# Weights split inside the first attention, and the first experts' outputs scattered into token order

## The chip, the cores and the metric

The kernel runs on one core of one Trainium2 chip. The metric is the device time of one execution in microseconds (us). The kernel before was run three times: 1630.93 us median, 1628.58 to 1631.85.

## The reference, cut to what matters

Two transformer layers, each with cross attention to a short context and then a mixture of experts. There are 4096 tokens (16 batches of 256) of 256 features, and 77 context rows per batch.

```
x = x + xattn0(layernorm(x), ctx)      # 16 heads of 16, q and k normalised per head
x = x + moe0(layernorm(x))             # 8 experts, top 2, hidden 512, silu(gate) * up
x = x + xattn1(layernorm(x), ctx)      # one head of 256; out = (x + attended) @ Wo.T + bo
x = x + moe1(layernorm(x))             # 32 experts, top 4, hidden 128, and a shared expert
```

In moe0 each token goes to its two best experts, with weights from a softmax over its two logits: `out[token] += weight * expert(x[token])`.

## The kernel before, in words

The program is a sequence of phases. In each, the five engines run their own lists of instructions, and a barrier of all engines stands between two phases.

**First projections** (`qkv_phase`). They leave transposed queries and keys and the values in SBUF.

**First attention** (`attention0_phase`, lines 470 to 789). It works in units: 32 tiles of 128 tokens with two groups of 8 heads each give 64 units. Step u of each engine's list handles parts of several units (a software pipeline; `T_RAW` to `T_R` are the offsets). SyncE loads at the start what later phases need, last among it the first experts' gate and up weights w13 (8 MB, L546). ScalarE's step copies the transposed probabilities (L670), takes the exponentials (L675) and copies attention outputs (L682, L689, L696). VectorE's step takes maxima and differences (L615, L620), adds the residual (L649), normalises (L138, L143, L153) and finds the top experts (L656 to L467). GpSimd prepares the masked keys (L583), copies queries (L592), adds a bias to x (L599) and inverts roots (L116, L118). TensorE's step is scores, transposes of probabilities, products with the values, and the output projection and router products of older tiles.

**First routing** (`route0_phase`, L1113). VectorE sorts the tokens by expert (`Router.vector`, L877): one-hots of the chosen experts (L889, L894), counts from TensorE (L848, L849), a chain of small dependent operations (L904 to L939, each behind a wait for the one before through `link`), and then 64 pairs of one-hot tiles (L946, L948; ring of 8) which TensorE multiplies (L856) into a table that says which token sits in which slot. At the end come the two routing weights (L1146 to L1151, with ScalarE's exponential L1163) and the token numbers (L958). TensorE's list also holds the folding of the second attention's weights (`fold_keys` L1003 and L1008, `fold_values` L1018 to L1024), then twelve products for its keys (`keys`, L1049), and then, one after each eight pairs, eight products for its values (`values`, L1061 a bias row by a matmul with one row, L1064 the products; one PSUM bank, so that each waits for ScalarE's copy L1079 of the last). In the same phase `Split` parts w13 in two, a rounded part and the rest, in 16 pieces of 1024 columns: ScalarE rounds into w13_low (L1099), GpSimd subtracts (L1110), ScalarE rounds w13 in place (L1104). ScalarE does one piece per event, before its copy for keys or values. SyncE loads the down weights w2 (L974).

**First experts** (`moe0_phase`, L1182). 72 slot tiles of 128 tokens, each of one expert. GpSimd gathers the rows of a tile from DRAM (L1216, four tiles ahead), TensorE transposes them (L1303), multiplies with both parts of w13 (L1317, three products for each block), transposes (L1327) and multiplies with w2 (L1338). VectorE copies the result out of PSUM (L1283) into one of two buffers and SyncE stores it (L1229) in slot order to y0 in DRAM.

**Second attention** (`attention1_phase`, L1342). One step per tile of 128 tokens. SyncE loads x1 (L1404), GpSimd gathers each token's two expert rows from y0 (L1434, two indirect DMAs for a tile) behind its root inversions (L116, L118) for the two layer norms. VectorE sums x1 and the two rows by their weights (L1460, L1469). ScalarE issues the load of the next experts' weights gu (8 MB, L1519) in steps 4 to 11. Then come the second routing (`route1_phase`, the same `Router`), the second experts and the last sum.

## Time and profile before

| | |
|---|---|
| median of three runs | 1630.93 us |
| profiled execution, its own time | 1629.62 us |
| its span, first to last instruction | 1627.7 us |
| mean granted TensorE clock | 0.901 of full speed |
| TensorE matmul busy | 1402.5 us (86%) |
| VectorE busy | 851.2 us (52%) |
| ScalarE busy | 523.0 us (32%) |
| GpSimd busy | 649.0 us (40%) |
| DMA moved | 161.43 MB, 99 GB/s over the span |

Times of instructions are counted from the start of the span. PE is TensorE's matmuls, PEld its weight loads, DVE VectorE, ACT ScalarE, POOL GpSimd, SP SyncE. An fp32 matmul stands in the trace as two records. An engine's busy share of the whole span says little about what one stage waits for, so the stages are read one by one, and a record in brackets at a row's end says how long the engine stood idle before it and what ended that.

### The profile page before, as it was taken

Reading aid. Unit: us, or ns where it says so; the run is one execution under the profiler, and the core shown is the slowest. Engines: PE = TensorE matmul, PEld = TensorE weight load, DVE = VectorE, ACT = ScalarE, POOL = GpSimd, SP = SyncE. Lnnn points to the kernel's source line nnn. Section 1 sums busy time; section 2 is a strip of 40 time slices with the busy share of each in tenths; the row PEclk is TensorE's granted clock in tenths of the full one; section 3 lists DMA queues with packets and bytes.
Section 4 is the critical chain, followed back from the end, with each engine's and each line's share of the span. In section 5 each row is a group of like instructions: output and inputs, shape, how many; then the busy total and the mean of one; then the engine's idle time right before and its main releaser. Section 6 shows DMA issues by size and latency. Waiting matters only on the chain. (4 is left out here: it accounts for less than half of the span.)

```text
span 1627.7 us, 28769 instructions
## 1 busy us (share of the span) xinstructions
PE 1402.5 (86%) x7582; PEld 1063.3 (65%) x7583; DVE 851.2 (52%) x2251; ACT 523.0 (32%) x1082; POOL 649.0 (40%) x809
## 2 busy tenths in 40 slices
PE   7968999997779999999994677778699999989960
PEld 4646777774338888888883566634478888854540
DVE  4855888876832323332233677689713333325543
ACT  1454555554513222222221222322033333311100
POOL 1222444333512111111104666333265555517776
PEclk9988999997559999999997778889789999989985
DMA  2216111111003111111114744211165555755553
GB/s 85 60 48 279 53 55 48 58 52 49 27 4 107 52 52 50 50 49 51 52 39 156 263 125 126 90 57 37 39 229 163 161 163 160 142 135 167 166 152 116
DMA packets 106241, 161.43 MB, mean 99 GB/s; under 512 B 16067, under 2 KB 86340, under 8 KB 103878
## 3 DMA queue, kind: packets, MB, share of 16 engines
q1 hardware_dynamic: 81654, 92.84, 16.8%
q0 software_dynamic: 20352, 55.60, 13.1%
q10 hardware_dynamic: 4176, 12.27, 2.2%
q8 instruction: 28, 0.46, 0.1%
q14 instruction: 31, 0.25, 0.1%
HBM read 107.70 MB, written 52.96 MB: 99 GB/s over the span
## 5 line engine op out<-in xcount | busy, mean ns | idle before, releaser
L1860 POOL DMA_INDIRECT m_xg<-t_xn,token x160 | 151.3, 945 | 102.9 <-PE psum L1952 68.4
L1964 PE MATMUL psum<-gu,m_xT 128*128 x640 | 154.6, 385 | 0.0
L2024 POOL DMA_INDIRECT su_yg<-t_y,slot x128 | 123.4, 964 | 69.7 <-issue 34.4
L1216 POOL DMA_INDIRECT m_xg<-t_xn,token x54 | 51.3, 950 | 242.1 <-PE psum L1303 206.1
L1338 PE MATMUL psum<-w,m_hT 128*128 x576 | 136.3, 380 | 0.8 <-ACT m_hT L1257 0.8
L1276 DVE TENSOR_TENSOR m_h<-psum,m_h 128x512 f32<-128x512 f32 x72 | 49.8, 692 | 163.6 <-ACT m_h L1251 163.6
L1964 PEld LDWEIGHTS psum<-gu,m_xT 128*128 128x128 f32 x640 | 117.7, 194 | 13.2
L1317 PE MATMUL psum<-w,m_xT_high 128*128 x288 | 120.6, 419 | 0.0
L1923 DVE TENSOR_TENSOR m_h<-psum,m_sg 128x256 f32<-128x256 f32 x80 | 33.9, 424 | 161.4 <-ACT m_sg L1902 161.4
L1317 PE MATMUL psum<-w_low,m_xT_high 128*128 x288 | 114.1, 396 | 0.0
L1317 PE MATMUL psum<-w,m_xT_low 128*128 x288 | 114.0, 396 | 0.0
L1338 PEld LDWEIGHTS psum<-w,m_hT 128*128 128x128 f32 x576 | 103.8, 190 | 12.4 <-issue 1.2
L670 ACT ACTIVATE at_prT<-psum 77x1024 f32<-77x1024 f32 x64 | 65.3, 1021 | 101.9 <-PE psum L724 101.9
L713 PE MATMUL psum<-at_kblk,at_q_s 128*128 128x308 f32 x256 | 82.2, 445 | 14.8 <-POOL at_q_s L592 9.1
L1251 ACT ACTIVATE m_h<-psum 128x512 f32<-128x512 f32 x72 | 43.0, 597 | 152.6 <-PE psum L1317 152.6
L1434 POOL DMA_INDIRECT at_yg<-t_y,slot x64 | 65.0, 1016 | 54.5 <-POOLq L96 38.9
L1985 PE MATMUL psum<-dn,m_hT 128*128 x320 | 82.8, 383 | 2.8 <-DVE m_y L1931 2.5
L1257 ACT ACTIVATE m_hT<-psum 128x512 f32<-128x512 f32 x72 | 43.3, 602 | 114.0 <-PE psum L1338 114.0
L1645 PE MATMUL psum<-xn4T,sg_w 128*128 128x512 f32 x128 | 66.9, 649 | 13.2 <-DMA sd_w<-in_sd 8.6
L1655 PE MATMUL psum<-sd_w,sh_h 128*128 128x256 f32 x256 | 68.4, 414 | 8.2 <-DVE su_kept L1710 8.2
L946 DVE TENSOR_SCALAR r_at_lo<-iota,r_lo 128x128 f16<-128x128 f16 x192 | 63.2, 329 | 17.8 <-PE psum L856 17.8
L1895 ACT ACTIVATE m_xT<-psum 128x512 f32<-128x512 f32 x80 | 47.8, 597 | 74.9 <-PE psum L1952 74.8
(277 smaller groups left out, 3080.1 us busy)
## 6 DMA issues: line engine op xcount, KB each, us to landing
t_y<-m_y SPq DMA_DIRECT2D x80, 256.0 KB, 2.2
w<-in_w SPq DMA_DIRECT2D x8, 1024.0 KB
t_x<-at_x SPq DMA_DIRECT2D x64, 128.0 KB, 1.9
gu<-in_gu ACTq DMA_DIRECT2D x8, 1024.0 KB
t_y<-top_v SPq DMA_DIRECT2D x36, 128.0 KB, 1.7
t_y<-top_i SPq DMA_DIRECT2D x36, 128.0 KB, 1.7
w<-in_x SPq DMA_DIRECT2D x16, 256.0 KB, 2.7
at_x_in<-in_x SPq DMA_DIRECT2D x32, 128.0 KB, 2.1
```

The costliest lines, as they stand in the source:

```text
L670: act.activation(prT[p][0:LK, :].rearrange("p (a k) -> p a k", a=2), ps_tp[0:LK, :, :], ACT.Copy)\
L713: last = pe.matmul(ps_s[:, a, 0:HW], q_s[p][:, gr * P:(gr + 1) * P], kblk[b.mod(2)][:, (2 * gr + a) * HW:(2 * gr + a + 1) * HW], start=Tru ...
L946: dve.tensor_scalar(self.at_lo[i][:, :], g.iota16[:, 0:P], self.lo[:, bass.ds(c.n, 1)], None, ALU.is_equal)
L1317: last = pe.matmul(ps_gu[p][:, half, :], x[p][:, tile], w[:, at], start=(c == 0 and w is w13_high and x is xT_high), stop=(c == DC - 1 and ...
L1338: last = pe.matmul(ps_y[:, 0:D], hT[:, c * P:(c + 1) * P], g.w2[:, bass.ds(ex * (MC * D) + c * D, D)], start=(c == 0), stop=(c == MC - 1))
L1434: pool.indirect_dma_start(out=yg[k][p][:, :], out_offset=None, in_=g.y0, in_offset=bass.IndirectOffsetOnAxis(ap=g.slot[:, at:at + 1], axis ...
L1645: last = pe.matmul(ps[:, :], w[:, d * MS + m * P:d * MS + (m + 1) * P], g.xn4T[:, bass.ds(block.n * 512 + (d * NTOK + self.t0 * P), 512)], ...
L1655: last = pe.matmul(self.ps_y[:, 0:D], self.h[4 * t.div(4).mod(2) + m][:, q * P:(q + 1) * P], g.sd_w[:, m * D:(m + 1) * D], start=(m == 0), ...
L1860: pool.indirect_dma_start(out=xg[p][:, k * D:(k + 1) * D], out_offset=None, in_=g.xn4, in_offset=bass.IndirectOffsetOnAxis(ap=g.token[:, a ...
L1964: last = pe.matmul(ps_gu[p][:, k * 2 * M1:(k + 1) * 2 * M1], xT[p][:, at:at + P], g.gu[:, bass.ds(ex[k] * (DC * 2 * M1) + c * 2 * M1, 2 * ...
L1985: last = pe.matmul(ps_y[p][:, k * D:(k + 1) * D], hT[j.mod(HELD)][:, k * P:(k + 1) * P], g.dn[:, bass.ds(ex[k] * D, D)], start=True, stop= ...
L2024: pool.indirect_dma_start(out=yg[p][k][:, :], out_offset=None, in_=g.y1, in_offset=bass.IndirectOffsetOnAxis(ap=g.slot[:, at:at + 1], axis ...
```

## The change

1. The split of w13 leaves the routing phase. In the first attention, ScalarE and GpSimd do 64 pieces of 256 columns, one in each step from step 8 on: ScalarE rounds a piece into one of four buffers (`T_HIGH`), GpSimd subtracts (`T_LOW`), and ScalarE issues a DMA of the rest to DRAM and rounds w13 in place (`T_ROUND`). The routing phase loads the rest (8 MB) into w13_low.
2. In the routing phase TensorE does the counts first, then the folding, then opens the table; the twelve key products and eight value products follow one after each three pairs. The value products have no bias matmul any more: SyncE writes the bias as a 78th row of v1, and the second attention multiplies with 78 rows (a row of ones under the probabilities). The routing weights are taken before the counts arrive, in both routing phases.
3. The router keeps a table for each of a token's two choices, and VectorE works out from them a destination row for each slot (`dest`). In the experts' phase GpSimd scatters a tile's result to y0 by `dest`, six tiles behind its gathers, and SyncE stores nothing. Rows of empty slots go behind the tokens' rows.
4. In the second attention SyncE loads x1 and the two rows of each token with plain DMAs, up to three tiles ahead; GpSimd gathers nothing.

The core of the diff:

```diff
+        low = [sb(f"low{i}", [P, CHUNK], F32R) for i in range(4)]
...
+        T_HIGH, T_LOW, T_ROUND = 8, 9 + LEAD, 10
...
-            sp.wait_ge(s_next, (12 + E0) * 16)
+            sp.wait_ge(s_next, 12 * 16)
+            for st in low_st:
+                sp.wait_ge(st, CHUNKS // 4 * 16)
...
+                i = chunk_at(u, T_LOW)
+                if i is not None:
+                    pool.wait_ge(w_high, i.n + 1)
+                    pool.tensor_tensor(low[i.mod(4)][:, :], chunk(i), low[i.mod(4)][:, :], ALU.subtract).then_inc(w_low, 1)
...
+                i = chunk_at(u, T_HIGH)
+                if i is not None:
+                    if i.loop is None and i.off == 0:
+                        act.wait_ge(s_w13, E0 * 16)
+
+                    wait(act, low_st[i.mod(4)], i.div(4).n * 16)
+                    act.activation(low[i.mod(4)][:, :], chunk(i), ACT.Copy).then_inc(w_high, 1)
...
+                i = chunk_at(u, T_ROUND)
+                if i is not None:
+                    act.wait_ge(w_low, i.n + 1)
+                    act.dma_start(g.w13_low_d[:, bass.ds(i.n * CHUNK, CHUNK)], low[i.mod(4)][:, :].bitcast(F32))\
+                        .then_inc(low_st[i.mod(4)], 16)
+                    act.activation(chunk(i).bitcast(F32R), chunk(i), ACT.Copy).then_inc(w_round, 1)
...
+CHUNKS = 64
+CHUNK = E0 * DC * 2 * M0 // CHUNKS
...
+        self.tables = K if scatter else 1
+        if scatter:
+            self.first_choice, self.both, self.upper, self.row, self.second, self.pad = (
+                sb(n, [P, NS]) for n in ("first_choice", "both", "upper", "row", "second", "pad"))
+
+    def table(self, k):
+
+        at = (k % self.tables) * self.NS
+        return self.ps_tab[:, at:at + self.NS]
+
...
-        pe.matmul(self.ps_tab[:, 0:self.NS], self.at_lo[i][:, :], self.at_hi[i][:, :],
+        pe.matmul(self.table(c.mod(self.K)), self.at_lo[i][:, :], self.at_hi[i][:, :],
...
+        weights(dve, link)
...
-        weights(dve, link)
...
+        link(dve.tensor_copy(self.first_choice[:, :], self.table(0)))
+        link(dve.tensor_tensor(self.both[:, :], self.table(1), self.first_choice[:, :], ALU.add))
+        link(dve.tensor_scalar(self.upper[:, :], self.both[:, :], 0.0, None, ALU.is_gt))
+        link(dve.tensor_tensor(self.row[:, :], self.both[:, :], self.upper[:, :], ALU.subtract))
+        dve.tensor_scalar(g.token[:, 0:NS], self.row[:, :], float(MID), None, ALU.add).then_inc(self.s_table, 1)
+
+        dve.tensor_scalar(self.second[:, :], self.table(1), 0.0, None, ALU.not_equal)
+        link(dve.tensor_scalar(self.pad[:, :], self.both[:, :], 0.0, None, ALU.is_equal))
+        dve.wait_ge(self.s_pad, 16)
+        dve.tensor_tensor(self.pad[:, :], self.pad[:, :], self.pad_row[:, :], ALU.mult)
+        link(dve.scalar_tensor_tensor(self.row[:, :], self.row[:, :], float(K), self.second[:, :], ALU.mult, ALU.add))
+        link(dve.tensor_tensor(self.row[:, :], self.row[:, :], self.pad[:, :], ALU.add))
+        dve.tensor_scalar(g.dest[:, :], self.row[:, :], float(K * MID), None, ALU.add)
...
-            pe.matmul(out, g.ones[0:1, 0:LK], self.vb[0:1, :], start=True, stop=False)
             for c in range(DC):
                 at = (c * NB + 2 * i + a) * LK
                 last = pe.matmul(out, self.ctxT[:, at:at + LK], self.vo[:, c * D:(c + 1) * D],
-                                 start=False, stop=(c == DC - 1))
+                                 start=(c == 0), stop=(c == DC - 1))
...
-        r = Router(nc, ctx, sem, g, "r0", E0, K0, NS0, (g.pair[0], g.pair[1], g.bank[4]), space, 8)
...
+            sp.dma_start(r.pad_row[:, :], g.ins["pad_row"]).then_inc(r.s_pad, 16)
+            n = E0 * DC * 2 * M0 // LOW
+            for i in range(LOW):
+                sp.dma_start(g.w13_low[:, i * n:(i + 1) * n].bitcast(F32), g.w13_low_d[:, i * n:(i + 1) * n]).then_inc(s_low, 16)
+            sp.wait_ge(kv.f_out, kv.FOLDS)
+
+            sp.dma_start(g.v1[LK:LK + 1, :].rearrange("p (b d) -> p b d", d=D),
+                         kv.vb.unsqueeze(1).broadcast_to([1, NB, D])).then_inc(s_vb, 16)
             sp.wait_ge(kv.k_out, NB // kv.KB)
             sp.dma_start(g.beta, kv.beta[0:1, :]).then_inc(s_beta, 16)
...
+            sp.wait_ge(s_vb, 16)
+            sp.wait_ge(s_low, 16 * LOW)
...
+            act.wait_ge(r.s_wdiff, 1)
+
+            act.activation(r.wexp[:, :], r.wsum[:, :], ACT.Exp).then_inc(r.s_wexp, 1)
             kv.folded(act)
             for event in range(kv.events):
-                split.scalar(act, event)
                 kv.scalar(act, event)
-            act.wait_ge(r.s_wdiff, 1)
-
-            act.activation(r.wexp[:, :], r.wsum[:, :], ACT.Exp).then_inc(r.s_wexp, 1)
-
-        @block.gpsimd
-        def _(pool):
-            split.gpsimd(pool)
...
             PAIRS = NT * K0
+            EACH = PAIRS // kv.events
+            r.tensor_counts(pe)
             kv.fold_keys(pe)
-            r.tensor_counts(pe)
             kv.fold_values(pe)
-            kv.keys(pe, 0, len(kv.pieces))
             r.tensor_table_open(pe)
 
             for i in range(PAIRS):
                 r.tensor_table(pe, At(None, 0, i))
-                if (i + 1) % (2 * PAIRS // NB) == 0:
-                    kv.values(pe, i // (2 * PAIRS // NB))
+                if (i + 1) % EACH == 0 and i // EACH < kv.events:
+                    n = i // EACH
+                    if n < len(kv.pieces):
+                        kv.keys(pe, n, n + 1)
+                    else:
+                        kv.values(pe, n - len(kv.pieces))
             r.tensor_table_close(pe)
...
+            for s in range(NS0 + BEHIND):
+                j = s
+                if j < NS0:
+                    p = j % GB
+
+                    wait_alone(pool, x_t, j + 1 - GB, passed)
+                    pool.indirect_dma_start(out=xg[p][:, :], out_offset=None, in_=g.xn,
+                                            in_offset=bass.IndirectOffsetOnAxis(ap=g.token[:, j:j + 1], axis=0))\
+                        .then_inc(s_g[p], 16)
+                j = s - BEHIND
+                if j >= 0:
+                    p = j % 2
+
+                    wait_alone(pool, y_out, j + 1, passed)
+                    pool.indirect_dma_start(out=g.y0, out_offset=bass.IndirectOffsetOnAxis(ap=g.dest[:, j:j + 1], axis=0),
+                                            in_=y[p][:, :], in_offset=None).then_inc(y_st[p], 16)
...
-
-            def store(j):
-                p = j.mod(2)
-                sp.wait_ge(y_out, j.n + 1)
-                sp.dma_start(g.y0[bass.ds(j.n * P, P), :], y[p][:, :]).then_inc(y_st[p], 16)
-
-            steps(sp, 2, NS0, NS0, 2, store)
...
+            sp.dma_start(g.tokval[:, :], g.ins["tokval"]).then_inc(s_next, 16)
...
-                    wait(sp, x2_done, t.shift(-1).n)
-                    sp.dma_start(x1[p][:, :], g.x1[rows(t), :]).then_inc(s_x1[p], 16)
+
+                    wait(sp, x2_done, t.shift(1 - GB).n)
+                    sp.dma_start(x1[t.mod(GB)][:, :], g.x1[rows(t), :]).then_inc(s_y[t.mod(GB)], 16)
+                    sp.dma_start(yg[t.mod(GB)][:, :].rearrange("p (k n) -> p k n", k=K0),
+                                 g.y0[bass.ds(t.n * (K0 * P), K0 * P), :].rearrange("(p k) n -> p k n", k=K0))\
+                        .then_inc(s_y[t.mod(GB)], 16)
...
-                if (t := stage(s, 0)) is not None:
-
-                    p = t.mod(GB)
-
-                    wait_alone(pool, x2_done, t.shift(1 - GB).n, passed[1])
-                    for k in range(K0):
-                        at = t.n * K0 + k
-                        pool.indirect_dma_start(out=yg[k][p][:, :], out_offset=None, in_=g.y0,
-                                                in_offset=bass.IndirectOffsetOnAxis(ap=g.slot[:, at:at + 1], axis=0))\
-                            .then_inc(s_y[k][p], 16)
...
-                    dve.wait_ge(s_x1[t.mod(2)], (t.div(2).n + 1) * 16)
-                    dve.wait_ge(s_y[0][q], (t.div(GB).n + 1) * 16)
+                    dve.wait_ge(s_y[q], (t.div(GB).n + 1) * 32)
...
-                    pe.matmul(ps_wo[p][:, 0:D], prT[p][0:LK, :], g.v1[0:LK, bass.ds(b.n * D, D)], start=False, stop=True)\
+
+                    pe.matmul(ps_wo[p][:, 0:D], prT[p][0:LK + 1, :], g.v1[0:LK + 1, bass.ds(b.n * D, D)],
+                              start=False, stop=True)\
...
+        "tokval0": np.arange(NT, dtype=f)[None, :] * P + np.arange(P, dtype=f)[:, None] - MID + (np.arange(NT)[None, :] >= NT // 2),
+        "pad_row": (K0 * MID + np.arange(NS0)[None, :] * P + np.arange(P)[:, None]).astype(f),
...
+    low_d = nc.dram_tensor("t_w13_low", (P, E0 * DC * 2 * M0), F32, kind="Internal").ap()
```

## Rows read from the trace of the kernel before

**Rows 1.** Windows: length; busy of PE, PEld, DVE, ACT, POOL; clock, DMA share, GB/s.
```profile
160.00:362.00 202.00, 202.00 (x1947) 160.62 (x1946) 167.42 (x433) 116.13 (x190) 85.12 (x146) 1.00 0.16 53
...
362.00:383.00 21.00, 13.58 (x98) 10.01 (x96) 11.28 (x51) 5.48 (x12) 4.54 (x10) 0.78 0.15 51
...
383.00:485.00 102.00, 80.81 (x247) 39.70 (x247) 66.67 (x161) 42.41 (x59) 37.35 (x16) 0.62 0.06 21
```

**Rows 2.** VectorE's timeline in the first routing: start, length, idle before in brackets.
```profile
384.68 0.29 DVE L894 TENSOR_TENSOR w<-r_onehot 128x256 bf16<-128x256 bf16 x1
...
389.79 0.60 DVE L904 COPY w<-psum 128x256 f32<-128x256 f32 x1 [4.82 <-PE psum L849]
...
395.40 1.52 DVE L930 CAST slot<-r_slot_f 128x64 int32<-128x64 f32 x1
...
410.75 2.39 DVE L946 TENSOR_SCALAR r_at_lo<-iota,r_lo 128x128 f16<-128x128 f16 x1
...
424.60 0.23 DVE L946 TENSOR_SCALAR r_at_lo<-iota,r_lo 128x128 f16<-128x128 f16 x1
```

**Rows 3.** GpSimd's subtraction, all instructions grouped: count, busy us, mean ns, idle before.
```profile
L1110 POOL TENSOR_TENSOR w_low<-w,w_low 128x1024 fp32r<-128x1024 f32 x16 | 37.4, 2362 | 34.6 <-ACT w_low L1099 34.6
```

**Rows 4.** Timeline of the first routing: products, and a copy of values.
```profile
383.44 4.85 PE L1003 MATMUL psum<-w 128*128 128x384 f32 x8 [2.23 <-PEq L96]
...
393.42 4.57 PE L1049 MATMUL psum<-w 128*128 128x308 f32 x16 [0.46 <-ACT w L1040]
...
473.11 0.59 ACT L1079 ACTIVATE kv<-psum 77x512 f32<-77x512 f32 x1 [6.12 <-PE psum L1064]
...
473.76 1.13 PE L1061 MATMUL psum<-w,ones 1*77 1x256 f32 x2 [0.20 <-ACT kv L1079]
...
474.82 1.99 PE L1064 MATMUL psum<-w 128*77 128x256 f32 x4
```

**Rows 5.** Timeline at the end of the first routing, and the first gather.
```profile
480.57 0.18 DVE L1149 TENSOR_SCALAR r_wsum<-r_wexp 128x32 f32<-128x32 f32 x1 [10.54 <-ACT r_wexp L1163]
...
481.40 0.23 DVE L958 TENSOR_SCALAR token<-psum 128x72 int32<-128x72 f32 x1
...
485.03 1.22 POOL L1216 DMA_INDIRECT m_xg<-t_xn,token  x1 [34.80 <-issue]
```

**Rows 6.** Windows of 3 us: two of the first routing, one of the load.
```profile
411.00:414.00 3.00, 2.01 (x8) 0.90 (x6) 3.00 (x2) 3.00 (x5) 3.00 (x2) 1.00 0.00 0
...
474.00:477.00 3.00, 3.00 (x7) 1.18 (x7) 0.00 (x0) 0.00 (x0) 0.00 (x0) 0.50 0.00 0
...
144.00:147.00 3.00, 3.00 (x35) 2.38 (x34) 1.66 (x3) 2.02 (x4) 0.00 (x0) 1.00 1.01 418
```

**Rows 7.** Groups of instructions in the first attention, 160 to 362 us.
```profile
L153 DVE TENSOR_SCALAR at_xn<-at_x,at_ln_mv,at_ln_rstd 128x256 f32<-128x256 f32 x27 | 19.0, 705 | 0.0
...
L649 DVE TENSOR_TENSOR at_x<-psum,at_xb 128x256 f32<-128x256 f32 x27 | 11.5, 425 | 5.3 <-PE psum L767 4.8
...
L656 DVE COPY at_lg<-psum 128x8 f32<-128x8 f32 x27 | 4.5, 167 | 6.3 <-PE psum L775 5.8
...
L670 ACT ACTIVATE at_prT<-psum 77x1024 f32<-77x1024 f32 x54 | 55.1, 1021 | 84.9 <-PE psum L724 84.9
...
L689 ACT ACTIVATE at_oT<-psum 128x256 f32<-128x256 f32 x27 | 9.9, 368 | 0.0
...
L599 POOL TENSOR_TENSOR at_xb<-at_x_in,at_bp 128x256 f32<-128x256 f32 x27 | 19.6, 727 | 0.0
```

**Rows 8.** The page: gathers of the first experts, stores of their results.
```profile
L1216 POOL DMA_INDIRECT m_xg<-t_xn,token x54 | 51.3, 950 | 242.1 <-PE psum L1303 206.1
...
t_y<-top_v SPq DMA_DIRECT2D x36, 128.0 KB, 1.7
```

**Rows 9.** Waits in the second attention, 880 to 1045 us: total us, times, longest.
```profile
DVE at_x L1460 <- DVE at_x L1453: 5.4, 20, 0.6
...
DVE at_xm L153 <- DMA t_xn<-at_xm: 4.2, 2, 4.0
```

More of the change, by code:

```diff
@@ L530, in tile_at, with chunk_at, chunk @@
             return s.div(2) if s.mod(2) == 0 and s.within(NU) else None
+        T_HIGH, T_LOW, T_ROUND = 8, 9 + LEAD, 10
+        def chunk_at(u, skew):
+            i = u.shift(-skew)
+            return i if i.within(CHUNKS) else None
+        def chunk(i):
+            return g.w13[:, bass.ds(i.n * CHUNK, CHUNK)]
         @block.sync
@@ L1121, in route0_phase @@
         space = g.w2[:, W2_LATE * W2_COLS:W2_LATE * W2_COLS + ROUTE0_SPACE]
-        r = Router(nc, ctx, sem, g, "r0", E0, K0, NS0, (g.pair[0], g.pair[1], g.bank[4]), space, 8)
+        r = Router(nc, ctx, sem, g, "r0", E0, K0, NS0, (g.pair[0], g.pair[1], g.bank[4]), space, 8, scatter=True)
+        r.pad_row = ctx.enter_context(nc.sbuf_tensor("r0_pad_row", [P, NS0], F32))
         kv = KeysValues(nc, ctx, sem, g, g.bank[5:7], g.bank[7])
-        split = Split(sem, g.w13[:, :], g.w13_low[:, :], 16)
-        s_w2, s_beta = sem("w2"), sem("s_beta")
+        s_w2, s_beta, s_low, s_vb, r.s_pad = (sem(n) for n in ("w2", "s_beta", "s_low", "s_vb", "s_pad"))
+        LOW = 8
         block = ctx.enter_context(nc.Block())
@@ L1441, in _ @@
         def _(dve):
+            for i in range(2):
+                dve.memset(prT[i][:, :], 1.0).then_inc(pr_ones, 1)
             dve.wait_ge(s_w, 4 * 16)
@@ L1524, in step @@
                     wait(act, wo_mm, t.shift(-1).n)
+                    if t.loop is None and t.off < 2:
+                        act.wait_ge(pr_ones, t.off + 1)
                     act.activation(prT[p][0:LK, :], ps_t[0:LK, 0:P], ACT.Copy).then_inc(p_out, 1)
```

75 lines of the change are left out of this document (28 added, 47 removed).

## The prediction

> **What bounds the kernel now.** I read first the busy time by stage, because the change touches four stages, then the timeline of the first routing, then the waits of the attentions. In the steady part of the first attention TensorE is busy for 202.00 of 202.00 us, at clock 1.00; 27 tiles take it, 7.48 us each. VectorE is busy for 167.42, ScalarE for 116.13, GpSimd for 85.12 [rows 1]. So this stage is TensorE's, and work for ScalarE and GpSimd is free there as long as it makes nobody late. Behind it come 21.00 us of tail, in which TensorE is busy for 13.58. The first routing (383 to 485) has no such bound: TensorE 80.81 of 102.00 us, at a mean clock of 0.62 [rows 1].
>
> Its timeline shows why. The mask is done at 384.68 + 0.29 = 384.97. Then VectorE stands for 4.82 us, since TensorE does its key folds first and the counts only at 389.5. From L904 (389.79) to L930 (395.40) the chain takes 5.61 us. There something changes: L930 takes 1.52 us, and a one-hot tile L946 takes 2.39 us at 410.75 but 0.23 us at 424.60 [rows 2]. GpSimd's 16 subtractions of 2362 ns each [rows 3] are what runs beside the long ones. The trace reads as if such a VectorE instruction waits for the whole subtraction beside it. The Trainium skill, SBUF — State Buffer, "Who interferes with whom", says just that of VectorE's two-port modes and GpSimd (the one that starts first blocks the other for its whole length); by that rule, the trace agrees.
>
> Later the stage is TensorE's. At 474 to 477 it is busy for 3.00 of 3.00 us with clock 0.50, the lower level (1.2 GHz). At 411 to 414 it was busy for only 2.01 of 3.00 us, clock still 1.00 [rows 6]: it was starved by the split and the slow pairs, the clock fell after that, and the value products were done at half speed. VectorE waits 10.54 us for ScalarE's Exp, which stands behind them, and token (L958) ends at 481.63; the first gather goes at 485.03 [rows 5].
>
> **The first routing, term by term.** Now counts come first, so folds start at about 385.4. The folds take 383.44 to 392.96 (0.46 before 393.42) [rows 4], 9.5 us with the counts in them, so they end at about 394.9. Meanwhile VectorE does the weights (four short operations and one Exp on ScalarE, some 2 us, from 385 to 387), then the 5.61 us up to L930 and six operations of 0.2 to 0.3 us, once no subtraction stands beside them: 387 + 5.6 + 1.6 = 394.2. So the table opens at 394.9, by TensorE.
>
> Then twenty events. A key product is four records, 4.57 / 4 = 1.14 us [rows 4]; three pairs add 0 to 0.37 each if they hide nothing; I take 0.3 in all, because a pair's small product runs under others in most rows: 1.45 x 12 = 17.4. VectorE needs some 0.2 us x 6 = 1.4 for three pairs [rows 2], and has a ring of eight: just hidden. If it isn't, it costs tenths of a microsecond per event. A value event has two halves. In the row each half is 1.13 (bias) + 1.99, all at clock 0.50 [rows 4, 6]. Without the bias it is 2 x 1.99 = 4.0 us at that clock and 2.0 at 1.00, plus 0.65 for the copy that the one bank waits for (0.59 long [rows 4]): 4.65 or 2.65. All eight: 37.2 or 21.2 us. I take five at 2.65 and three at 4.65, 27.2: in this stage TensorE is nearly always fed, but small pairs and waits stand between the products, and the clock has been seen to fall here. The close and the last pairs 0.5, and twelve dependent VectorE operations of some 0.21 us [rows 5], 2.5: the end is at 394.9 + 17.4 + 27.2 + 3.0 = 442.5, against 481.63. That is **-39.1**; with full clock -45.1, with the low one in all values -29.1, and in the keys too (12 x 1.14 more) -15. The 3.4 us to the first gather stay.
>
> The rest of w13 (8.4 MB) is now loaded in this phase. The load of w13 in the first attention moved 418 GB/s with the queues full [rows 6]; at that rate it is 20 us, 385 to 406, and the loads that follow it in SyncE's queue (bias row, beta, w2) still end before 442. The bound on the other side: at under 8.4 MB / 50 us = 170 GB/s it would end after the routing.
>
> **The first attention.** Added per step are on ScalarE a copy and a rounding of 256 columns, 0.37 us each by L689's 368 ns, and one DMA issue; on GpSimd a subtraction of 0.73 by L599. ScalarE stood for 84.9 us in 54 steps before L670, 1.57 each, waiting for TensorE; 0.74 fits, with 0.8 left. GpSimd has 202.00 - 85.12 = 117 us, and 54 x 0.73 = 39 fit [rows 1, 7]. What can be late is the chain itself: L670 by a copy ahead of it, and VectorE by a subtraction. VectorE's slack is the time it waits for TensorE at L649 and L656, (4.8 + 5.8) / 27 = 0.39 us per tile [rows 7]. Only L153 and some tiny copies read and write SBUF alone there; the others read PSUM. Bounds: nothing, and one 0.73 per tile less 0.39 of slack for 32 tiles, +11 (and 2 more for ScalarE). L153 takes 705 ns already beside L599's 727, so it may hold that wait today; I take +1. In the tail nothing is hidden by TensorE: about ten steps, up to 0.74 + 0.1 each. Bounds 0 and +8, I take +3. w13 is in at about 148 us, before ScalarE's first rounding at about 151, so no wait there. Together **+4**. By the rule of the Trainium skill named above (same page and section) each of the 64 subtractions could hold VectorE once, 64 x 0.73 = 47 us less 13 of slack: +34 for this stage; no row here shows such a hold in it.
>
> **The first experts.** GpSimd issues 72 scatters beside its gathers. A gather took 950 ns, and before them it stood for 242.1 us [rows 8], so 72 x 0.95 = 68 fit. No slot tile waits for that; the last result leaves by a scatter instead of a store (1.7 us median [rows 8]), bound 0 to +3, **+1**. TensorE's pace there I leave as it is: 206.1 of GpSimd's 242.1 us ended with TensorE's L1303, so GpSimd waits for TensorE and not the reverse.
>
> **The second attention.** GpSimd's two gathers per tile go, 64 in all. Its stage is a chain of VectorE, GpSimd's inversions and VectorE; the gathers lie in GpSimd's idle time, so losing them is nearly free. L1460's wait behind L1453 is 5.4 us in 20, and there is one stall of 4.0 us at L153 for a store of xm [rows 9], in the time when gu is loaded; plain loads in place of gathers may shift that either way. Against the gain: a 78th row in products, free. Bounds -8 and +5, **-3**. Weights earlier in the second routing: 0.
>
> **Sum.** -39.1 + 4 + 1 - 3 = -37.1. On the profiled execution's 1629.62 that is 1592.5; the median of the runs shown is 1.3 higher, so **1593.8 us**. About 0.2% (3.3 us) is what a measurement of this kernel can tell from no change.
>
> **The rivals.** *Clock full through the values*: -45.1, sum -43.1, 1587.8, and 1584 if the attention costs nothing too. For it: no starving by the split any more. Chance 0.27. *Clock low through them*: all eight, -27.1, 1603.8, and with the keys too 1618. For it: once down, it stayed at 0.50 to the end with TensorE 3.00 of 3.00 busy [rows 6]. Chance 0.17. *The attention pays*: VectorE is held once a tile, +13 instead of +1, about 1606; or the low part is loaded at under 170 GB/s, with the same price. Chance 0.07. *Slower*: the subtractions hold VectorE at each operation that follows, three per tile by 0.73: 32 x 3 x 0.73 = 70, less 13 of slack, +57; 1630.9 - 37 + 56 = 1650. It decides the sign from 37 / 32 + 0.39 = 1.55 us of delay per tile. Against it: most VectorE operations there read PSUM, and L599's 727 ns stand beside them today at clock 1.00. Chance 0.03. *The scatter and loads bring nothing, the split is merely moved and the routing stays with its pairs*: VectorE's one-hots stay long for another reason than the subtraction; then only the bias (8 x 2.26 = 18) and the 10.5 us at the end are saved: 1630.9 - 28.6 + 2 = 1604. Chance 0.04. My forecast has 0.42, on its own 1590 to 1599.
>
> The range 1582 to 1610 leaves out a little at each end. Faster 0.95, same 0.02, slower 0.03.
>
> **What the profile will show.** Right: steady stage still at 7.5 us per tile with TensorE busy throughout; L946 near 0.23 us from the first pair; L904 near 387; table open near 395; token near 442; clock in the value products 1.00 first; TensorE's time in L1064 under 31. Wrong: L649 or L656 with no wait for TensorE any more and TensorE with gaps before its scores; a wait of SyncE for the low part after the last VectorE operation; L1216 no longer ahead of TensorE by waits on L1303; and a second attention longer by its loads. The sum stands or falls with two numbers, TensorE's clock from 412 to 440 and VectorE's idle time in the first attention.

## The result, and the profile after

The kernel after takes **1576.22 us** (median of 8 runs, 1575.02 to 1577.61), the kernel before 1630.05 (median of 8, 1627.26 to 1633.62). The ratio is 0.9669, with a 95% interval of 0.9658 to 0.9679. That is 54 us less where 37 were forecast, and below the range of 1582 to 1610. The profiled execution has a span of 1573.2 us against 1627.7.

Landmarks of the two timelines, taken at the same operation in each, show where the 54.5 us of span went:

| from, to | before | after | difference | forecast |
|---|---|---|---|---|
| start to the routing's first operation | 383.44 | 384.95 | +1.51 | +4 |
| to the first gather of the experts | 101.59 | 51.22 | -50.37 | -39.1 |
| to the last result copied (L1283, L1328) | 381.01 | 381.46 | +0.45 | +1, with the next |
| to the second attention's first sum | 10.28 | 13.64 | +3.36 | |
| to the second router's first operation | 185.47 | 174.84 | -10.63 | -3 |
| to its table's opening (r_begun) | 48.23 | 49.70 | +1.47 | 0 |
| to the end | 517.68 | 517.39 | -0.29 | 0 |

The windows by stage, to be read against [rows 1]: first attention, its tail, the routing.

```profile
160.00:362.00 202.00, 202.00 (x1946) 160.74 (x1945) 170.90 (x433) 152.17 (x297) 123.00 (x200) 1.00 0.26 87
...
362.00:384.50 22.50, 14.11 (x99) 10.46 (x97) 12.99 (x51) 12.32 (x31) 10.89 (x19) 0.76 0.32 112
...
385.00:434.50 49.50, 40.95 (x215) 26.85 (x215) 35.89 (x171) 13.46 (x27) 0.00 (x0) 0.94 0.55 214
```

The steady part is as long as it was, TensorE busy for all of it and with as many records (1946 and 1947), though ScalarE has gone from 116.13 to 152.17 us and GpSimd from 85.12 to 123.00. The routing has a clock of 0.94 in place of 0.62.

VectorE's timeline in the routing, to be read against [rows 2]:

```profile
386.19 0.29 DVE L942 TENSOR_TENSOR w<-r_onehot 128x256 bf16<-128x256 bf16 x1
...
387.74 0.59 DVE L953 COPY w<-psum 128x256 f32<-128x256 f32 x1
...
393.32 0.19 DVE L979 CAST slot<-r_slot_f 128x64 int32<-128x64 f32 x1
...
394.76 0.23 DVE L995 TENSOR_SCALAR r_at_lo<-iota,r_lo 128x128 f16<-128x128 f16 x1
```

The counts are copied at 387.74, where it was 389.79, and the conversion that took 1.52 us takes 0.19. The first one-hot takes 0.23.

TensorE's timeline in the routing, one key event and two value events, to be read against [rows 4] (the second ends at the view's edge, so only six of its eight records are in it):

```profile
398.14 1.28 PE L1113 MATMUL psum<-w 128*128 128x308 f32 x4
...
414.10 1.95 PE L1127 MATMUL psum<-w 128*77 128x256 f32 x8 [0.58 <-ACT kv L1142]
...
416.74 1.52 PE L1127 MATMUL psum<-w 128*77 128x256 f32 x6 [0.59 <-ACT kv L1142]
```

Keys come each 1.21 us, and a value event each 2.64 us: eight products in 1.95 with no bias, and 0.58 of waiting for ScalarE's copy. No key or value event is at the low clock; the folds ahead of them begin at it, as the clock is at 0.50 from 373.8 to 390.8.

The end of the routing, VectorE and then GpSimd, against [rows 5]:

```profile
434.35 0.20 DVE L1022 TENSOR_SCALAR dest<-r_row 128x72 int32<-128x72 f32 x1
```

```profile
436.17 1.22 POOL L1261 DMA_INDIRECT m_xg<-t_xn,token  x1 [54.87 <-POOLq L96]
```

The last operation ends at 434.55 and the gather goes at 436.17, 1.62 us later instead of 3.40.

### The profile page after: what moved, and what is told of

Same layout as the page of the kernel before. It is cut to its first block and busy times, and to the rows that moved or that the text cites. A ratio compares the mean times of both kernels' runs of the same rounds, so it can differ in the third digit from the quotient of the medians.

```text
span 1573.2 us, 28921 instructions
## 1 busy us (share of the span) xinstructions
PE 1360.0 (86%) x7550; PEld 1048.6 (67%) x7551; DVE 826.2 (53%) x2263; ACT 537.2 (34%) x1178; POOL 666.7 (42%) x865
## 5 line engine op out<-in xcount | busy, mean ns | idle before, releaser
L1269 POOL DMA_INDIRECT t_y<-top_v,dest x36 | 35.5, 987 | 109.1 <-DVE top_v L1328 108.8
L1269 POOL DMA_INDIRECT t_y<-top_i,dest x36 | 35.5, 986 | 108.6 <-DVE top_i L1328 103.1
```

Source lines behind the costliest of these rows:

```text
L1269: pool.indirect_dma_start(out=g.y0, out_offset=bass.IndirectOffsetOnAxis(ap=g.dest[:, j:j + 1], axis=0), in_=y[p][:, :], in_offset=None).t ...
```

## The experiments

Times are medians, each beside runs of the kernel before on the same chip (1630.3 to 1633.8 there); ratios are to those. "Routing" is from its first operation to the first gather.

### e1: no split in the first attention

```diff
-            return i if i.within(CHUNKS) else None
+            return None
...
-                sp.dma_start(g.w13_low[:, i * n:(i + 1) * n].bitcast(F32), g.w13_low_d[:, i * n:(i + 1) * n]).then_inc(s_low, 16)
+                sp.dma_start(g.w13_low[:, i * n:(i + 1) * n].bitcast(F32), g.ins["w13"][:, i * n:(i + 1) * n]).then_inc(s_low, 16)
```

> The kernel after without the split's work in the first attention: no rounding, no subtraction, no DMA there; the routing phase loads the unrounded w13 in place of the rest (same bytes), so the first experts' products have a wrong low part. Theory (the streamed split costs the attention only its tail): the routing begins at about 383.4 again instead of 384.95, all later stages are as in the kernel after, so about 1574.7 us. Rival (the steady part pays too, hidden by chance in this trace): 1570 or less. If nothing was paid at all: 1576.2.

1580.1 us, 1573.66 to 1583.15, ratio 0.9670 (0.9646 to 0.9694): no difference from the kernel after that can be told. The profiled run began its routing at 386.34, later than with the split, after a slow start of the attention (clock 0.75 in 116 to 160 us instead of 0.82). So this run settles nothing by itself. Of the profiles whose attention did not start so, those without the streamed split (the kernel before, e2 and e3) began their routing at 383.15 to 383.81, and those with it (the kernel after, e4, e5, e6, e8) at 384.91 to 385.17: 1.1 to 2.0 us. That is argued from those profiles, not shown by a run made for it.

What the split did to the steady part stands in the groups of 160 to 362 us, against [rows 7]:

```profile
L153 DVE TENSOR_SCALAR at_xn<-at_x,at_ln_mv,at_ln_rstd 128x256 f32<-128x256 f32 x27 | 22.4, 829 | 0.0
...
L696 ACT ACTIVATE at_prT<-psum 77x1024 f32<-77x1024 f32 x54 | 55.1, 1021 | 46.5 <-PE psum L756 46.5
...
L611 POOL TENSOR_TENSOR at_low<-w,at_low 128x256 fp32r<-128x256 f32 x54 | 39.5, 732 | 0.0
```

L153 went from 705 to 829 ns: GpSimd's subtractions do hold it, 27 x 0.124 = 3.3 us. VectorE's busy time rose by 3.5 us in all, and its idle time took it in. ScalarE's idle time before its copies fell from 84.9 to 46.5 us and still ended with TensorE. The two large operations that read PSUM (L615 and L620, after L634 and L639) kept their 0.80 us. So the 1.5 us are not here; they lie in the tail, where nothing covers: its last four L153 come 0.1, 0.4, 0.6 and 0.9 us later than before.

### e2 and e3: the split put back; only GpSimd's part of it

```diff
+class Split:
...
             for event in range(kv.events):
+                split.scalar(act, event)
                 kv.scalar(act, event)
...
+            split.gpsimd(pool)
```

> The kernel after with only the split put back into the routing phase (ScalarE one piece ahead of each copy, GpSimd subtracting), as in the kernel before; TensorE's new order, the missing bias products, the scatter all stay. Theory (the split is what made the routing long: it starves TensorE, lengthens the one-hots, and the clock falls): key events go from 1.21 to about 2.3 us, one-hots to 2.4 us while a subtraction runs, clock falls to 0.5 before the values are done, routing about 30 us longer than in the kernel after (80 instead of 50), total about 1605. Rival (TensorE's order and the bias were the larger part): routing under 60 us, total under 1586.

1607.46 us, ratio 0.9851 (0.9835 to 0.9867); routing 81.77 us. The theory holds. The windows of that run:

```profile
400.00:420.00 20.00, 8.98 (x35) 5.53 (x35) 19.12 (x32) 14.47 (x20) 15.51 (x7) 0.78 0.15 53
...
439.00:444.00 5.00, 4.28 (x14) 2.47 (x15) 3.98 (x23) 0.79 (x2) 0.00 (x0) 0.50 0.01 3
...
446.00:459.00 13.00, 10.07 (x56) 6.53 (x55) 5.86 (x23) 6.75 (x9) 3.54 (x2) 1.00 0.00 0
```

From 400 to 420 TensorE is busy for 8.98 of 20 us: it waits for one-hots (4.41 us at one place). And now the point that I had not read from the kernel before: the clock is at 0.50 in 439 to 444 and **back at 1.00** in 446 to 459. It falls three times in this routing (at 404, 418 and 438 us), each time while TensorE waits for one-hots, and each time it is back 5 to 6 us after TensorE has products again.

For e3, ScalarE does nothing for the split, and GpSimd subtracts without waiting:

```diff
+        @block.gpsimd
+        def _(pool):
+            for i in range(16):
+                part = g.w13[:, i * 1024:(i + 1) * 1024]
+                pool.tensor_tensor(g.w13_low[:, i * 1024:(i + 1) * 1024], part, part, ALU.subtract).then_inc(s_low, 1)
```

> The kernel after without the streamed split and without the load of the low part, but with 16 subtractions of 1024 columns on GpSimd in the routing phase that wait for nobody (38 us end to end; they make the low part zero, so the first experts' low products add nothing); ScalarE has no part of it. It separates GpSimd's hold on VectorE from ScalarE's work. Theory (GpSimd holds VectorE): the operations behind the counts and the one-hots take up to 2.4 us each until about 423, so only some 16 SBUF operations of VectorE pass in that time; TensorE is starved, the clock falls, and the routing is 30 us longer or more: 1605 to 1620. Rival (ScalarE's occupation was what starved TensorE): routing within 5 us of the kernel after, about 1578.

1605.73 us, ratio 0.9841 (0.9824 to 0.9857); routing 80.10 us. GpSimd's hold on VectorE is enough for nearly all of the loss (28.9 us of the 30.6 in e2). VectorE's timeline at the start of that routing:

```profile
385.04 1.93 DVE L933 CAST r_ones<-ones 128x128 bf16<-128x128 f32 x1
...
386.93 0.11 DVE L934 MEMSET r_zero<- 128x64 uint32 x1
...
391.17 1.86 DVE L941 TENSOR_TENSOR w<-r_onehot 128x256 bf16<-128x256 bf16 x1
```

A conversion that took 0.22 us takes 1.93, while a memset between them takes 0.11. The Trainium skill, SBUF — State Buffer, "Who interferes with whom", says that VectorE's two-port forms (copies and casts among them) and GpSimd block each other for a whole instruction, and that a form with two inputs in SBUF contends with an instruction of GpSimd that reads SBUF; by that rule, the trace agrees.

### e4: the scatter undone

```diff
-        r = Router(nc, ctx, sem, g, "r0", E0, K0, NS0, (g.pair[0], g.pair[1], g.bank[4]), space, 8, scatter=True)
+        r = Router(nc, ctx, sem, g, "r0", E0, K0, NS0, (g.pair[0], g.pair[1], g.bank[4]), space, 8)
...
+                sp.dma_start(g.y0[bass.ds(j.n * P, P), :], y[p][:, :]).then_inc(y_st[p], 16)
...
+                        pool.indirect_dma_start(out=yg[k][p][:, :], out_offset=None, in_=g.y0,
```

> The kernel after with the scatter undone: one table, stores in slot order by SyncE, two gathers per tile on GpSimd in the second attention; the split and the new order stay. Theory (the plain loads are what shortened the second attention): stage from first sum to next router 10 us longer, its start 3.4 us earlier, routing's end 1.5 us earlier, so about 1576.2 + 5.5 = 1582. Rival (the second attention got shorter by the clock it happened to be granted, not by the loads): within 2 us of 1576.

1580.39 us, ratio 0.9684 (0.9667 to 0.9700). That is 0.0015 to 0.0021 more than the kernel after (0.9669, and 0.9663 in e5), some 3 us, with intervals that overlap, so the totals alone decide little between the 5.5 us of the theory and nothing. The landmarks decide on the stage. The routing is 2.2 us shorter (49.05: ten of VectorE's last eleven operations are gone, and the barrier comes earlier), the way to the first sum 3.3 shorter (10.37), the second attention 7.4 longer (182.27). Together with 0.6 less in the experts and 0.4 less in the second routing that is only 1 us; the other 4.5 us of this profile lie behind the second router's table, where the code is the same, and e1, which has scatter and loads, has 4.0 us there too. So by the stages that they touch the scatter and the plain loads give about 1 us together. The waits of its second attention, and below them those of the kernel after, total us, times, longest; [rows 9] has the kernel before:

```profile
DVE at_x L1504 <- DMA at_x<-t_x: 6.7, 1, 6.7
...
DVE at_x L1504 <- DVE at_x L1497: 5.1, 21, 0.5
...
DVE at_xm L153 <- DMA t_xn<-at_xm: 1.2, 2, 0.9
```

```profile
DVE at_x L1499 <- DMA at_yg<-t_y: 7.2, 1, 7.2
...
DVE at_x L1499 <- DVE at_x L1493: 4.7, 21, 0.5
...
DVE at_xm L153 <- DMA t_xn<-at_xm: 0.2, 1, 0.2
```

Of the 4.2 us at L153 in the kernel before, this run has only 1.2. So about 3 of the 10.6 us that the second attention gained between the two profiles are a wait for a store that comes and goes, and 7 are the loads. The wait of one sum for the other (5.4 in the kernel before, 5.1 here, 4.7 after) is not where they lie.

### e5: the kernel after again

> The kernel after, unchanged, as the base of this group of runs and to see what its stages repeat to: the routing phase within 0.5 us of 51.2 (routing start to first gather), the second attention within 3 us of 174.8 (first sum to the second router's first operation). Total 1576 to 1579.

1576.96 us, ratio 0.9663 (0.9643 to 0.9684). Routing 51.31, second attention 174.53: these two stages repeat within 0.3 us. The stretch from the second router's table to the end does not: it is 1.2 us longer here.

### e6, e7, e9, e10, e11: the bias products and the clock

e6 is the kernel after with the bias products back, e7 has the split back too:

```diff
             out = self.bank_v[0:LK, a * D:(a + 1) * D]
+            pe.matmul(out, g.ones[0:1, 0:LK], self.vb[0:1, :], start=True, stop=False)
...
-                                 start=(c == 0), stop=(c == DC - 1))
+                                 start=False, stop=(c == DC - 1))
```

> The kernel after with the bias products back in front of the value products (16 matmuls of one row; the second attention then adds the bias twice, so its result is off by one bias). Theory A (a bias product is only its own time): at full clock 1.13 / 2 = 0.57 us for each half, 16 of them, +9 us in the routing, total about 1586. Theory B (beside its own time a product of one row lets the clock fall, or keeps it down): the clock falls during the values and each value event goes to about 6 us: +27 us, about 1604.

1602.70 us, ratio 0.9801 (0.9749 to 0.9853); routing 76.90 us instead of 51.22. Windows, and one half's value products in each of them:

```profile
412.00:421.00 9.00, 7.83 (x37) 3.90 (x36) 3.89 (x20) 1.69 (x3) 0.00 (x0) 1.00 0.37 126
...
424.00:457.00 33.00, 30.49 (x74) 13.19 (x73) 4.61 (x23) 2.92 (x5) 0.00 (x0) 0.50 0.00 0
```

```profile
416.51 1.09 PE L1128 MATMUL psum<-w 128*77 128x256 f32 x4
...
425.67 1.99 PE L1128 MATMUL psum<-w 128*77 128x256 f32 x4
```

The clock is at 1.00 when the values begin, falls at about 422, after two and a half events, and is at 0.50 from there on. TensorE has no long wait anywhere; its records cover 30.49 of 33.00 us. The same product takes 1.09 us in the first window and 1.99 in the second. The Trainium skill, TensorE: Matmul & The Clock Gate, "What's actually happening", says that the clock follows how busy TensorE has recently been; here it is busy by its records and the clock is low, so the measurement decides: the share of time that the records cover does not foretell the clock. One of the four runs took 1588.52 us where the others took 1602.62 to 1605.04. Its mean granted clock is 0.925, near the 0.923 of the kernel after, and theirs are 0.911 to 0.913: by these it kept its clock through the values. So with the bias the clock fell in three runs of four.

> The kernel after with both the split back in the routing phase and the bias products back (bias added twice again). With the split alone the clock fell at 406, 423 and 439 us and each time came back within about 5 us of products; in the kernel before it fell at 415 and did not come back until 493. Theory B (products of one row keep a fallen clock down): after the fall at about 439 us it stays at 0.5 through the remaining seven value events, 6.6 us each instead of 2.64: about 28 us above the split alone, 1635. Theory A (no such effect): about 9 us above it, 1616.

1636.28 us, ratio 1.0034 (1.0016 to 1.0053); routing 111.70 us. With these two put back the whole gain is gone. The routing is even 10 us longer than in the kernel before, as the values begin 52.6 us into it instead of 43.3: the key products now stand between pairs, and wait for them. The window of its values:

```profile
440.00:490.00 50.00, 46.49 (x112) 19.96 (x113) 8.64 (x44) 11.71 (x15) 7.03 (x3) 0.50 0.00 0
```

The clock fell at 435 us, while TensorE waited for one-hots and before the first bias product (438.8), and was at 0.50 until 507; in e2, the same kernel but for the bias, it came back at 445. So a part of the 29 us between them is the bias products' own time, at the low clock 8 x 2.26 = 18 us, and the rest what the low clock adds to the others.

e11 puts a product of 128 rows in the place of the one of one row:

```diff
+            at = (2 * i + a) * LK
+            pe.matmul(out, self.ctxT[:, at:at + LK], self.vo[:, 0:D], start=True, stop=False)
```

> The kernel after with a product of 128 rows (a second time the first half's product) in the place of each bias product of one row: same number and length of instructions as with the bias back, only the rows differ (the values are wrong). Theory (it is the single row that lets the clock fall): the clock stays at full speed, 16 x 0.5 to 0.6 us more in the routing, first gather at about 445: about 1585. Rival (any third product, or the longer stage, does it): as with the bias back, about 1602.

1585.34 us, ratio 0.9717 (0.9683 to 0.9750); routing 58.29 us. The clock stays up, in this window of its values:

```profile
413.00:441.00 28.00, 23.91 (x128) 15.71 (x126) 9.15 (x46) 4.82 (x9) 0.00 (x0) 1.00 0.14 50
```

So in this order of products it is the row, not the count or the length of the products: 17 us lie between the medians of e6 and e11, and 18.6 between their routings.

e9 and e10 take one of the two causes out of the kernel before:

```diff
 (e9, kernel before)
-            pe.matmul(out, g.ones[0:1, 0:LK], self.vb[0:1, :], start=True, stop=False)
 (e10, kernel before)
+                sp.dma_start(g.w13_low[:, i * n:(i + 1) * n].bitcast(F32), g.ins["w13"][:, i * n:(i + 1) * n]).then_inc(s_low, 16)
...
-                split.scalar(act, event)
...
-            split.gpsimd(pool)
+            pass
```

> The kernel before without its 16 bias products in front of the value products (the bias is left out altogether); the split stays in the routing phase, TensorE's old order too. Theory (products of one row keep the fallen clock down): the clock comes back within the first value events, a value event goes from about 6.6 us to 3 (held by ScalarE's pieces of the split while these last, 2.6 after), and the routing ends about 27 us earlier: about 1603. Rival (only the bias products' own time is saved): 8 x 2.2 = 18 us at the low clock, about 1612.

1607.90 us, ratio 0.9851 (0.9815 to 0.9887), between the two expectations: 24.6 us less than the kernel before on that chip, where the theory had 27 and the rival 18; the routing is 22.7 us shorter (78.94). The first value event, the second and the fifth:

```profile
428.34 3.67 PE L1063 MATMUL psum<-w 128*77 128x256 f32 x8
...
432.70 2.50 PE L1063 MATMUL psum<-w 128*77 128x256 f32 x8 [0.20 <-ACT kv L1078]
...
447.95 1.93 PE L1063 MATMUL psum<-w 128*77 128x256 f32 x8
```

3.67 us, 2.50, then 1.93: the clock comes back within the second event, at 433.8. The subtractions go on starving TensorE until 447, and the clock is low once more from 440.7 to 444.1; so the gain is short of 27 us.

> The kernel before with the split's work left out of the routing phase and nowhere else done (w13_low is loaded with the unrounded w13); the bias and the old order stay. Theory (both causes are needed for the whole): keys take 1.14 us each instead of 2.3, the table opens at about 407, and value events run at full clock for two or three and then at the low one, as with the bias alone: 45 us from there, first gather at about 457 instead of 485: 28 us less, about 1602. Rival (the split was what let the clock fall): value events of 3.7 us throughout, first gather at about 442: about 1587.

1585.52 us, ratio 0.9728 (0.9695 to 0.9761). Here my theory failed and the rival held:

```profile
407.00:438.00 31.00, 28.04 (x161) 14.51 (x160) 21.95 (x114) 4.52 (x8) 0.00 (x0) 1.00 0.19 68
```

The clock stays at 1.00 through all eight value events, each with its two bias products (3.92 us). So a product of one row does not always bring the clock down: after three pairs it did (e6, in three runs of four), after eight pairs, which are small products of 128 rows, it did not. What it takes exactly stays open. And in the kernel before it was the split that brought the clock down, and the bias that kept it there.

### e8: TensorE's old order

```diff
-            r.tensor_counts(pe)
             kv.fold_keys(pe)
+            r.tensor_counts(pe)
             kv.fold_values(pe)
+            kv.keys(pe, 0, len(kv.pieces))
...
+                if (i + 1) % (2 * PAIRS // NB) == 0:
+                    kv.values(pe, i // (2 * PAIRS // NB))
```

> The kernel after with TensorE's order of before in the routing phase: key folds, counts, value folds, all twelve key products, then the table, one value product for each eight pairs. Theory (the order is worth little by itself): the counts come 4.9 us later but the chain behind them hides under the key products; the twelve keys take 14 us and the pairs start at about 409; eight pairs cost VectorE about 0.38 x 8 = 3.0 us against 2.64 of a value event, so the rest takes 8 x 3.1 = 25 us: about 3 us longer, total about 1579. Rival (TensorE waits for pairs between the value products and loses its clock): value events of 4.7 us or more, +16, total about 1595.

1576.75 us, ratio 0.9668 (0.9649 to 0.9687); routing 50.63 against 51.22. The new order gives nothing. A value event with its eight pairs takes some 3.1 us there, so VectorE's one-hots hold the values, but the twelve key products are through before, with no pairs between them. I had expected 3 us of loss; the routing is 0.6 shorter.

With this run the routing is measured for each order, with and without the two causes, in us:

| in the routing phase | old order | new order |
|---|---|---|
| split and bias | 101.59 (before) | 111.70 (e7) |
| split alone | 78.94 (e9) | 81.77 (e2) |
| bias alone | 57.70 (e10) | 76.90 (e6) |
| neither | 50.63 (e8) | 51.22 (after) |

The kernel before, e9 and e10 have no scatter, which costs 2.2 us here. The split is the larger cause in either order, and the two do not simply add up. The new order costs some 8 and 17 us where the bias products are, and under 1 us where they are not.

### e12 and e14: a faster version

```diff
 (e12)
-        wait(pe, self.v_out, i)
+        wait(pe, self.v_out, i - 1)
+        if i == 1:
+            pe.wait_ge(self.k_out, len(self.pieces) - 1)
...
-            out = self.bank_v[0:LK, a * D:(a + 1) * D]
+            out = self.v_bank(i)[0:LK, a * D:(a + 1) * D]     # odd i: a bank of the keys
...
+   attention1: wo, wr, rb, beta, tokval loaded by ScalarE's queue
+   second routing: weights(dve, link) at its old place
 (e14, on top)
-            dve.wait_ge(s_w, 4 * 16)
...
                     dve.wait_ge(s_mm, t.n + 1)
+                    if t.loop is None and t.off == 0:
+                        dve.wait_ge(s_w, 4 * 16)
```

> The kernel after with three edits: value products alternate between two PSUM banks (a value event 2.63 to about 2.0 us: -5), the small loads at the start of the second attention are issued by ScalarE's queue so that SyncE's first loads go at once (-2.4), and the weights of the second routing go back to their old place (-1). If each does what the traces say: about 1568. If the clock falls because of the shorter waits, or the second attention waits elsewhere: 1573 or more.

1571.86 us, ratio 0.9642 (0.9610 to 0.9674), where 1568 was expected; routing 46.49, 4.7 us less, since a value event now comes each 1.86 us:

```profile
416.02 1.93 PE L1135 MATMUL psum<-w 128*77 128x256 f32 x8
...
417.88 1.93 PE L1135 MATMUL psum<-w 128*77 128x256 f32 x8
```

The weights at their old place give 1.2 us (33.58 instead of 34.82 from the router's first conversion, behind its choice of experts, to r_begun). The loads gave nothing: the first sum comes 13.64 us after the last copy, as before. What it waits for:

```profile
DVE at_x L1503 <- DMA at_beta<-t_beta: 7.2, 1, 7.2
```

> The kernel of e12, with VectorE's wait for the small loads moved from the start of the second attention to its first use of them. In e12 the first sum waited 7.16 us for the last of them, beta (616 KB, 6.2 us to landing). Theory: the first sum then goes when x1 and the rows of tile 0 are in, about 3.5 us after their issue: 3 to 4 us earlier; some of it is given back since the first scores still wait for beta: total 1.5 to 3.5 us below e12, about 1569. Rival (the DMA engines are the limit, all loads of the stage's start must land before it gets going): same as e12, 1572.

**1567.62 us**, ratio 0.9597 (0.9583 to 0.9612), the lowest median; its interval just touches that of e12. The wait is now this:

```profile
DVE at_x L1502 <- DMA at_yg<-t_y: 3.6, 1, 3.6
```

The first sum comes 3.6 us earlier, and the second attention takes 2.9 more (177.63), since tile 0 waits for beta a little later. So by the profiles e14 has 0.7 us of e12 there, and the two spans are equal (1568.0 and 1567.9). The distance of the medians, 4.2 us, is larger than the traces explain: the profiled run is the slowest of e14's five and the fastest of e12's four.

### e13: gathers whose data nobody reads

```diff
+                        pool.indirect_dma_start(out=dummy[k][p][:, :], out_offset=None, in_=g.xn,
+                                                in_offset=bass.IndirectOffsetOnAxis(ap=g.token[:, at:at + 1], axis=0))\
+                            .then_inc(s_dummy[k][p], 16)
```

> The kernel after with two gathers per tile on GpSimd added in the second attention, as the kernel before had them, but into buffers that nobody reads (8 MB more by DMA); the plain loads stay. Theory (GpSimd's gathers are in front of its inversions and so in the chain, 0.13 us in most tiles): the stage from first sum to the second router goes from 174.8 to about 178 to 180, total about 1580. Rival (they were off the chain and the gain came from waiting for one load instead of three): 175, total within 2 us of 1577. A third way (DMA traffic makes the stage longer during the load of the next weights): 182 or more, with one or more stalls of some us in its first third.

1589.08 us, ratio 0.9737 (0.9718 to 0.9756), 12 us above the kernel after, where the theory had 1580. The second attention takes 178.87 us, as the theory said. GpSimd's inversions are a little later, in this run and below in the kernel after:

```profile
DVE at_xn L153 <- POOL at_lna_rstd L118: 29.0, 31, 1.5
```

```profile
DVE at_xn L153 <- POOL at_lna_rstd L118: 28.2, 31, 1.1
```

That is 0.8 us, so most of these 4 us lies elsewhere. Another 5.3 us lie behind the second router's table, where the code is the same: VectorE's wait for stores of m_y is 21.0 us there instead of 8.3 in e5. It is 18.8 in e1, which has no such gathers, so they need not be its cause. Why it varies, no run tells.

## Why the prediction was wrong

**The bound and the mechanism** were read rightly: the routing, starved by the split through GpSimd's hold on VectorE. e2 and e3 put 30 us back by it. L930 went from 1.52 to 0.19 us, the one-hots to 0.23, L904 came at 387.74 (387 forecast), the table opened at 396.6 with the phase starting 1.5 us later (394.9 forecast).

**Two steps failed; had either one held, the time would have been just inside the range.** The spans differ by 54.5 us, 17.4 more than the sum. The first step is the clock in the values. I took three of eight events at the low clock; none was. That is 27.2 - 21.0 = 6.2 us. The second is that losing the gathers is "nearly free": the second attention gave 10.0 us where I had 3, and its account stands below. Under the first lies a wrong reading: "it was starved by the split and the slow pairs, the clock fell after that". For the fall that is right, but for the nearly 80 us in which it did not come back (415 to 493), it isn't: by e9 it would have come back in the second value event but for the bias. I counted the bias products at their own length, 8 x 2.26 = 18 us, and took TensorE "3.00 of 3.00 busy" at 0.50 as a sign that a fallen clock stays down. e7 and e2 differ by the bias alone, and by 29 us; e6 and e11 by the number of rows, and by 17. The change takes out the one-row products, and the split that starved TensorE is gone too, and so the clock that I set against it was that of a kernel which no longer had either cause.

**Terms that were mis-sized.** A key event was 1.45, measured 1.21: three pairs add 0.1 and not 0.3 (2.9 us). The 3.4 us to the first gather did not "stay"; it is 1.62 to 1.66 in every kernel without work for GpSimd in the routing, and 3.21 to 3.47 in all that have one (before, e2, e3, e7, e9): 1.8 us. In before, e2 and e7 a load of instructions by DMA falls into the gap; in after and e6 it comes beside the first gather. The attention cost 1.5 instead of 4. The prediction says that only L153 and tiny copies read and write SBUF alone there; L138 does too, 428 ns each, and it was not held (428 ns after).

The second attention gave 10.0 instead of 3: 7.4 us of pitch and stall over its 31 steps, 3.2 in its last tiles (mean clock 0.83 instead of 0.77), less 0.6 for one more small load ahead of its first sum. The gathers were not free: with two idle ones per tile beside the plain loads the stage is 4.0 us longer (e13), of which 0.8 shows at GpSimd's inversions, and without the plain loads 7.4 (e4). By which wait the rest goes stays open.

The second routing cost 1.5 where I had nothing: the weights take 2.2 us where only 1.13 were free, and a product of 4096 columns (L976) took 5.26 instead of 4.43. The experts' +1 was 3.2: 0.45 up to the last copy, and 2.8 behind it, as the next phase's first load goes 6.06 us after that copy instead of 3.30, behind a last scatter instead of a store. That is just beyond the bound of 3.

**The rivals.** Full clock through the values was what happened, and its price too was short by 11.6 us, by the terms above. Its reason, no starving by the split any more, was half of it: in the new order, with the bias products kept, the clock falls without any starving (e6), and nothing in the prediction names them as a cause. "The attention pays" and "slower" fell: L153 was held, but by 0.12 us a tile against 0.39 of slack. "The split is merely moved" fell with L946 at 0.23 us. TensorE's new order, which the sum credited without a term of its own, is worth nothing by e8. One product in the working is off, too: 0.2 us x 6 is 1.2 and not 1.4, which changes nothing in the sum.

## What to carry to other kernels

Before a low clock of TensorE is put down to waiting, look at what its products are made of: a product of one row is busy in the records, and in three kernels here (before, e6, e7) the clock was at 0.50 with 92% and more of the time covered. Ask also what keeps a fallen clock down, and not only what made it fall: in the kernel before these were two things, and only runs with one of them alone told them apart. A bias is cheaper as one more row of a product that is there anyway. And a GpSimd operation on SBUF costs what it holds up on VectorE, so it belongs in a stage where VectorE mostly reads PSUM and has slack: 16 subtractions cost 29 us in the routing (e3), and the same work in 64 pieces some 1.5 us in the first attention.

## What was not expected of the hardware

- Value products with a bias product of one row and three small pairs between events let the clock fall from 1.00 to 0.50 with no wait longer than 0.6 us (e6, in three runs of four); 128 rows in its place do not (e11); with eight pairs between, it stays up (e10). With the bias, a fallen clock stayed at 0.50 for 50 us and more (before, e7); without it, it came back 5 to 8 us after TensorE had products again (e2, e9).
- GpSimd without work in a phase starts the next one 1.6 us sooner (1.62 to 1.66 in eleven profiles, 3.21 to 3.47 in five).
